# Attention kernel: the bf16 casts of a query on GpSimd, with new lists of work

**Profiler page.** The page is one execution under the profiler, slowest core; times in us unless marked ns, Lnnn a source line. Parts: engine busy times, 40 slices in busy tenths (PEclk is TensorE's granted clock), DMA queues, the critical chain, the costliest instruction groups (busy, mean ns, idle before and its releaser), DMA issues.

```text
span 1706.8 us, 29380 instructions
## 1 busy us (share of the span) xinstructions
PE 1569.7 (92%) x10491; PEld 874.2 (51%) x10604; DVE 1259.1 (74%) x2325; ACT 1015.4 (59%) x1721; POOL 496.6 (29%) x368
## 2 busy tenths in 40 slices
...
GB/s 274 319 336 234 151 24 65 38 99 25 77 42 131 23 84 36 130 33 86 64 129 93 66 53 88 96 30 74 54 120 21 83 38 135 24 84 23 126 71 83
DMA packets 176737, 160.56 MB, mean 94 GB/s; under 512 B 91722, under 2 KB 133066, under 8 KB 175570
## 3 DMA queue, kind: packets, MB, share of 16 engines
...
## 4 chain that ended last, share of the span: by engine, by line
PE 42%; issue 17%; DVE 11%; POOL 8%; ACT 4%; SPq 4%; DMA 3%; ACTq 0%; POOLq 0%; DVEq 0%
PE general L1706 8%; PE general L1587 7%; PE score_ps L1647 5%; POOL kept L1433 4%; PE score_ps L1646 4%; PE out_ps L1661 3%; PE general L1608 3%; PE out_ps L1682 3%; DVE a_lo L1523 2%; PE general L1604 2%; SPq L1085 2%; DVE q_aux L1478 2%; PE score_ps L1635 2%; PE general L1666 2%; PE out_ps L1672 2%
## 5 line engine op out<-in xcount | busy, mean ns | idle before, releaser
L1487 DVE TENSOR_REDUCE tops<-general 128x2 bf16<-128x308 f32 x1024 | 428.1, 470 | 48.5 <-PE general L1604 24.1
L1298 ACT ACTIVATE probs<-score_ps 128x512 f32<-128x512 f32 x512 | 294.8, 597 | 133.4 <-PE score_ps L1647 125.9
L1433 POOL TENSOR_TENSOR kept<-kept,inv_b 128x512 f32<-128x512 f32 x128 | 172.4, 1369 | 509.4 <-DMA inv_b<-scratch_inverses 488.0
L1474 DVE TENSOR_TENSOR q_pair<-general,q_pair 64x512 fp32r<-64x512 f32 x160 | 109.5, 684 | 163.1 <-ACT q_pair L1286 159.8
L1310 ACT ACTIVATE q_aux<-general 4x512 bf16<-4x512 bf16 x320 | 187.6, 586 | 16.9 <-PE general L1617 11.7
L1285 ACT ACTIVATE q_pair<-general 64x512 fp32r<-64x512 f32 x160 | 94.6, 591 | 133.8 <-PE general L1587 103.8
L1355 ACT ACTIVATE a_hi<-kept 128x512 fp32r<-128x512 f32 x160 | 93.5, 623 | 95.3 <-PE general L1706 60.0
L1647 PE MATMUL score_ps<-q_pair,w_pair 128*128 128x512 f32 x256 | 148.8, 586 | 0.0
L1523 DVE TENSOR_TENSOR a_lo<-kept,a_hi 128x512 fp32r<-128x512 f32 x160 | 129.3, 841 | 23.4 <-ACT a_hi L1355 22.6
L1322 ACT ACTIVATE kept<-out_ps 128x512 f32<-128x512 f32 x192 | 104.2, 595 | 70.4 <-PE general L1676 54.3
L1647 PE MATMUL score_ps<-q_pair,n_pair 128*128 128x512 f32 x256 | 144.5, 582 | 0.2 <-ACT probs L1298 0.2
...
## 6 DMA issues: line engine op xcount, KB each, us to landing
inv_b<-scratch_inverses SPq DMA_DIRECT2D x128, 256.0 KB, 4.8
...
```

Of the source, the lines that this page charges most:

```text
L1298: nc.scalar.activation(dst, score_ps[:, number % 2, :], ACT.Exp, scale=scale).then_inc(act_exp.sem, 1)
L1433: last = nc.gpsimd.tensor_tensor(tiles[i], tiles[i], (inv_b, inv_n)[n % 2][:, i, :], ALU.mult)
L1487: last = nc.vector.tensor_reduce(tops[:, n % 2, sub, 2 * pair:2 * pair + 2], src, AX_X, ALU.max)
```

**Old kernel.**

| what | value |
|---|---|
| median of 3 runs | 1703.9 us (1693.34 to 1705.22) |
| the profiled execution | 1708.63 us, span 1706.8 us |
| TensorE busy | 1569.7 us, 92% |
| VectorE busy | 1259.1 us, 74% |
| ScalarE busy | 1015.4 us, 59% |
| GpSimd busy | 496.6 us, 29% |
| VectorE, one subtraction of a query, 64x512 | 684 and 694 ns, 160 of each |
| VectorE, one reduction of a maximum, 128x308 | 470 ns, 1024 of them |
| chain that ended last | TensorE 42%, issue 17%, VectorE 11%, GpSimd 8% |

**Task.**

```python
# layers 0 and 2; everything is float32
q, k, v = x @ Wq, ctx @ Wk, ctx @ Wv            # 16 heads of 64
logits = einsum('bhqd,bhkd->bhqk', q, k) * 64 ** -0.5
logits = logits + col_bias                      # -20 * (1 - mask) at four of the keys
x = einsum('bhqk,bhkd->bhqd', softmax(logits), v).reshape(...) @ Wo + bo + x
# layers 1 and 3
xn = x * rsqrt(mean(x * x) + 1e-5) * norm_w
q, k, v = xn @ wq, ctx @ wk, ctx @ wv           # 16 heads of 16; 4 groups of keys and values
x = x + (softmax(q @ k.T * 0.25) @ v).reshape(...) @ wo
```

**Change tried.** Each query entry had two bf16 casts on VectorE, behind the two subtractions. Both are done by GpSimd now, as soon as ScalarE's copies are done, and the matmuls of the maxima wait for GpSimd. In the first four steps of the first window VectorE still casts. GpSimd waits for its latest other operation ahead of a cast, and for the cast itself behind it. The three lists have the same entries as before in another order (FIRST also holds one query more).

```diff
+        FIRST_CASTS = 4
+        pool_aux = signal("pool_aux", "query")
...
 # GpSimd
+            latest = []
+
             def do(it, what, n, k):
...
+                elif what == "query":
+
+                    if it == 0 and n < FIRST_CASTS:
+                        return
+                    wait(pool, act_query.sem, act_query.after(it, what, n, k))
+                    if latest:
+                        pool.wait_ge(*latest)
+                    t, s, j = half_of(n), slot(n), 2 * k
+                    if (it, n, k) == (0, 8, 0):
+                        pool.wait_ge(cleared, 1)
+                    nc.gpsimd.tensor_copy(q_aux[0:64, t, s, j, :], q_pair[0:64, s, j, :])
+                    nc.gpsimd.tensor_copy(q_aux[64:P, t, s, j + 1, :], q_pair[64:P, s, j + 1, :]).then_inc(pool_aux.sem, 1)
+                    wait(pool, pool_aux.sem, pool_aux.after(it, what, n, k) - 2 * FIRST_CASTS)
...
 # VectorE
                     nc.vector.tensor_tensor(q_pair[64:P, s, j, :], ps[0:64], q_pair[0:64, s, j, :], ALU.subtract)
                     last = nc.vector.tensor_tensor(q_pair[0:64, s, j + 1, :], ps[64:P], q_pair[64:P, s, j + 1, :], ALU.subtract)
                     last.then_inc(dve_query.sem, 1)
-                    nc.vector.tensor_copy(q_aux[0:64, t, s, j, :], q_pair[0:64, s, j, :])
-                    nc.vector.tensor_copy(q_aux[64:P, t, s, j + 1, :], q_pair[64:P, s, j + 1, :]).then_inc(dve_aux.sem, 1)
+                    if it == 0 and n < FIRST_CASTS:
+                        nc.vector.tensor_copy(q_aux[0:64, t, s, j, :], q_pair[0:64, s, j, :])
+                        nc.vector.tensor_copy(q_aux[64:P, t, s, j + 1, :], q_pair[64:P, s, j + 1, :]).then_inc(dve_aux.sem, 1)
...
 # TensorE, what == "max"
-                        wait(pe, dve_aux.sem, dve_aux.after(it, *query_for(n, k // 4)))
+                        if it == 0 and n < FIRST_CASTS:
+                            wait(pe, dve_aux.sem, dve_aux.after(it, *query_for(n, k // 4)))
+                        else:
+                            wait(pe, pool_aux.sem, pool_aux.after(it, *query_for(n, k // 4)) - 2 * FIRST_CASTS)
...
 # one step of ORDER, as an example of the new lists
-    rest 3, max 4 3, max 4 4, score 3 0, max 4 5, max 4 6, early 2, score 3 1, scale 3- 1, max 4 7,
-        norm 3- 1, max 5 0, score 3 2, max 5 1, low 3- 1, score 3 3, query 6 0, turn 4, split 2, max 5 2,
-        value 3 0, value 3 1, max 5 3,
+    rest 3, max 4 3, score 3 0, max 4 4, scale 3- 0, max 4 5, score 3 1, max 4 6, max 4 7, score 3 2,
+        max 5 0, max 5 1, score 3 3, value 3 0, norm 3- 0, max 5 2, max 5 3, max 5 4, low 3- 0, query 6 0,
+        turn 4, split 2, max 5 5, value 3 1, max 5 6,
```

More of the change, by code:

```diff
@@ L571 @@
 ORDER = """
[L572 to L577, removed]
@@ L585 @@
[L585 to L591, removed]
@@ L592 @@
[L592 to L611, removed]
@@ L612 @@
-    rest 15, value 14 1, scale 2 1, score 15 0, max 0+ 2, score 15 1, max 0+ 3, max 0+ 4, max 0+ 5,
-        score 15 2, max 0+ 6, score 15 3, output 2 0, norm 2 1, max 0+ 7, low 2 1, query 1+ 0, query 1+ 1,
-        turn 0+, value 15 1, output 2 1, sums 3
+    rest 0, max 1 1, score 0 0, max 1 2, max 1 3, score 0 1, max 1 4, max 1 5, max 1 6, sums 3-,
+        score 0 2, scale 2- 2, max 1 7, score 0 3, norm 2- 2, low 2- 2, query 2 0, scale 2- 3, turn 1,
+        value 0 0, value 0 1, output 2- 2, norm 2- 3, max 2 0, max 2 1,
@@ new lines @@
+    rest 1, low 2- 3, max 2 2, max 2 3, query 2 1, score 1 0, score 1 1, output 2- 3, max 2 4, max 2 5,
+        squares 1, score 1 2, score 1 3, max 2 6, max 2 7, query 3 0, query 3 1, square 1, turn 2,
+        value 1 0, value 1 1, rate 1, max 3 0, max 3 1, max 3 2, inverse 3-, early 2,
+    rest 2, score 2 0, max 3 3, max 3 4, score 2 1, max 3 5, max 3 6, max 3 7, score 2 2, score 2 3,
+        query 4 0, turn 3, value 2 0, value 2 1, max 4 0, max 4 1, max 4 2,
+    rest 3, max 4 3, score 3 0, max 4 4, scale 3- 0, max 4 5, score 3 1, max 4 6, max 4 7, score 3 2,
+        max 5 0, max 5 1, score 3 3, value 3 0, norm 3- 0, max 5 2, max 5 3, max 5 4, low 3- 0, query 6 0,
+        turn 4, split 2, max 5 5, value 3 1, max 5 6,
@@ new lines @@
+    rest 4, max 5 7, score 4 0, output 3- 0, max 6 0, turn 5, score 4 1, max 6 1, sums 0, max 6 2,
+        score 4 2, max 6 3, score 4 3, inverse 0, max 6 4, max 6 5, max 6 6,
+    rest 5, max 6 7, value 4 1, score 5 0, max 7 0, scale 3- 1, score 5 1, max 7 1, norm 3- 1, max 7 2,
+        low 3- 1, turn 6, score 5 2, scale 0 0, max 7 3, score 5 3, max 7 4, query 8 0, max 7 5,
+    rest 6, value 5 1, score 6 0, max 7 6, max 7 7, score 6 1, output 3- 1, norm 0 0, turn 7, score 6 2,
+        low 0 0, score 6 3, max 8 0, max 8 1, query 8 1,
@@ new lines @@
+    rest 7, value 6 1, score 7 0, max 8 2, max 8 3, score 7 1, score 7 2, scale 0 1, max 8 4, max 8 5,
+        max 8 6, score 7 3, output 0 0, max 8 7, norm 0 1, low 0 1, query 9 0, scale 0 2, query 9 1,
+        turn 8, value 7 1, output 0 1, scale 0 3, max 9 0,
+    rest 8, max 9 1, score 8 0, max 9 2, max 9 3, max 9 4, score 8 1, nkeys 0 0, max 9 5, norm 0 2,
+        max 9 6, score 8 2, max 9 7, score 8 3, low 0 2, query 10 0, query 10 1, nkeys 0 1, turn 9,
+        value 8 0, output 0 2, norm 0 3, max 10 0,
@@ new lines @@
+    rest 9, max 10 1, max 10 2, low 0 3, value 8 1, score 9 0, max 10 3, max 10 4, score 9 1, output 0 3,
+        score 9 2, max 10 5, max 10 6, max 10 7, nkeys 0 2, squares 3, score 9 3, query 11 0, query 11 1,
+        sums 1, turn 10, square 3, value 9 0, nkeys 0 3, value 9 1, rate 3, max 11 0, max 11 1,
+        inverse 1, max 11 2,
+    rest 10, max 11 3, max 11 4, score 10 0, score 10 1, max 11 5, score 10 2, max 11 6, max 11 7,
+        score 10 3, early 0+, query 12 0, turn 11, value 10 0, value 10 1, max 12 0, max 12 1,
@@ new lines @@
+    rest 11, max 12 2, scale 1 0, max 12 3, score 11 0, max 12 4, max 12 5, score 11 1, max 12 6, max 12 7,
+        score 11 2, max 13 0, value 11 0, max 13 1, max 13 2, score 11 3, norm 1 0, query 14 0, turn 12,
+        value 11 1, max 13 3,
+    rest 12, score 12 0, max 13 4, max 13 5, sums 2, max 13 6, max 13 7, max 14 0, score 12 1, max 14 1,
+        score 12 2, turn 13, scale 1 1, max 14 2, max 14 3, wkeys 0+ 0, max 14 4, score 12 3, inverse 2,
+        low 1 0, wkeys 0+ 1, split 0+, max 14 5, max 14 6,
@@ new lines @@
+    rest 13, value 12 1, score 13 0, max 14 7, max 15 0, score 13 1, output 1 0, turn 14, score 13 2,
+        max 15 1, score 13 3, norm 1 1, scale 2 0, max 15 2, max 15 3, low 1 1, query 0+ 0, max 15 4,
+    rest 14, value 13 1, max 15 5, max 15 6, score 14 0, score 14 1, max 15 7, output 1 1, norm 2 0,
+        score 14 2, turn 15, score 14 3, low 2 0, max 0+ 0, max 0+ 1, query 0+ 1, wkeys 0+ 2,
+    rest 15, value 14 1, wkeys 0+ 3, max 0+ 2, score 15 0, max 0+ 3, score 15 1, score 15 2, max 0+ 4,
+        max 0+ 5, max 0+ 6, scale 2 1, score 15 3, output 2 0, max 0+ 7, norm 2 1, low 2 1, query 1+ 0,
+        query 1+ 1, turn 0+, value 15 1, output 2 1, max 1+ 0
@@ L626 @@
[L626 to L653, removed]
-        query 2+ 1, turn 1+, value 0+ 0, output 2 2, norm 2 3, low 2 3, value 0+ 1,
@@ L655 @@
-    rest 1+, max 2+ 0, max 2+ 1, max 2+ 2, score 1+ 0, output 2 3, max 2+ 3, norm 3 0, score 1+ 1,
-        max 2+ 4, score 1+ 2, squares 1+, low 3 0, max 2+ 5, max 2+ 6, max 2+ 7, score 1+ 3, query 3+ 0,
-        query 3+ 1, square 1+, turn 2+, value 1+ 0, value 1+ 1, scale 3 1,
-    rest 2+, max 3+ 0, max 3+ 1, score 2+ 0, rate 1+, score 2+ 1, output 3 0, max 3+ 2, early 2+, max 3+ 3,
-        norm 3 1, max 3+ 4, low 3 1, score 2+ 2, max 3+ 5, value 2+ 0, max 3+ 6, max 3+ 7, score 2+ 3,
-        query 4+ 0, turn 3+, value 2+ 1, max 4+ 0, max 4+ 1,
@@ new lines @@
+    rest 8, score 8 0, scale 0 2, score 8 1, low 0 0, max 9 3, score 8 2, output 0 0, max 9 4, max 9 5,
+        norm 0 1, score 8 3, max 9 6, low 0 1, query 10 0, max 9 7, value 8 0, query 10 1, output 0 1,
+        norm 0 2, turn 9, low 0 2, scale 0 3, value 8 1, max 10 0, output 0 2, norm 0 3, max 10 1,
+    rest 9, max 10 2, score 9 0, low 0 3, max 10 3, max 10 4, score 9 1, max 10 5, score 9 2, output 0 3,
+        max 10 6, score 9 3, squares 3, max 10 7, query 11 0, query 11 1, turn 10, value 9 0, square 3,
+        value 9 1, rate 3, max 11 0, max 11 1, max 11 2,
@@ new lines @@
+    rest 13, value 12 1, max 14 4, max 14 5, scale 2 0, score 13 0, max 14 6, max 14 7, score 13 1,
+        score 13 2, wkeys 0+ 1, max 15 0, max 15 1, score 13 3, query 0+ 0, wkeys 0+ 2, max 15 2, turn 14,
+        value 13 1,
+    rest 14, scale 2 1, max 15 3, score 14 0, max 15 4, max 15 5, max 15 6, max 15 7, score 14 1, norm 2 0,
+        score 14 2, wkeys 0+ 3, score 14 3, max 0+ 0, max 0+ 1, turn 15, low 2 0, query 0+ 1, max 0+ 2,
+        value 14 1,
+    rest 15, output 2 0, score 15 0, score 15 1, max 0+ 3, max 0+ 4, norm 2 1, max 0+ 5, score 15 2,
```

(113 more changed lines are left out.)

108 lines of the change are left out of this document (43 added, 65 removed).

**Forecast.** The prediction took TensorE to bound the loop, with only its idle time, some 45 us, recoverable. From 1703.9 us it took 15 off, added 5 and took 3 off for head and tail: 1691 us, range 1667 to 1714.

**Outcome.** Faster: a run takes 1.5% less time than it did.

The kernel takes 1677.37 us (median of 4 runs, 1675.50 to 1677.65), the one before 1701.26 us (4 runs): a ratio of 0.9851, interval 0.9828 to 0.9874, or about 24 us less.

The account below looks back on a forecast made before the run.

Parts of the forecast that it names:

- TensorE sets the pace, and only its idle time can come back: In the loop: TensorE busy 193.26 of 200 us, so at most 6.7 us per 200, some 45 us, can return.
- The price of a cast on GpSimd, 0.65 us each: Query casts on GpSimd: estimated at 0.65 us each, adding about 200 us of work to GpSimd.
- about 50% busy in the loop: GpSimd in the loop: with the added casts it would be near 50% busy, which still fits.
- About 200 us were taken off VectorE: VectorE: nearly all 320 casts leave it, at 657 ns on average, about 200 us.
- Give back 15 us: TensorE's idle time: the wide maxima's 10.0 us wait on the cast and some waits on a late VectorE go, 15 us.
- The query comes up to 1 us sooner where GpSimd is free: Query casts: GpSimd can start as ScalarE finishes, beside the subtractions, so the bf16 query comes up to 1 us sooner.
- 5 us back, since GpSimd would meet the low parts of the attention more often: Attention's low parts on VectorE: they wait for GpSimd's operations more often, delaying output matmuls; 5 us lost.
- Head and tail 3 us: Before and after the loop: 3 us gained.
- The way to slower: GpSimd's in-order work: casts queued behind scales awaiting inverses stall TensorE, 1725 us; slower by over 1% had chance 0.14.

**Why the prediction was right in its direction and wrong in its size.**

The sum gave 13 us less, and 24 us less came. The main cause: VectorE, which works through one list in order, no longer spends 188 us on casts (160 of 518 ns and 160 of 657), so what TensorE needs of it comes sooner, and GpSimd has the bf16 query ready earlier than VectorE had; both only where no cast that TensorE needs soon stands behind a scale that waits for its inverses. The numbers that show it: with the casts on GpSimd and the old lists the kernel took 1725.6 us; with four scales moved behind queries, nothing else, 1676.1 us, as fast as the whole change (1677.4 us); with those four moves and the casts on VectorE 1703.3 us, no faster than before (ratio 0.9997). So the gain belongs to the casts, and what the new lists had to bring is that the casts are not held up. How much of it is VectorE's relief and how much the earlier query was measured in the new lists only: with the casts on VectorE they took 1752.4 us, with the casts on GpSimd but no earlier than VectorE would have them 1692.3, and with the early casts 1677.4.

- **TensorE sets the pace, and only its idle time can come back: right in the main.** Busy time nearly stayed (1569.7 and 1566.4 us) and 27.9 us of idle time went. It is no strict bound: in the two kernels with the four moves, idle time differed by 14.9 us and busy time by 13.3.
- **The price of a cast on GpSimd, 0.65 us each: right.** 613 and 612 ns measured, 186 us in all. The forecast of about 50% busy in the loop was a little high: 87.01 us of 200. About 200 us were taken off VectorE in the forecast, by one row for both casts of a pair; the first takes 518 ns and not 657, and VectorE's busy time fell by 186 us.
- **Give back 15 us: this is the step that failed, by its size.** It was read from the waits of the wide maxima for the cast (10.0 us) and a few for VectorE's other work. The loop alone became about 24 us shorter between two equal landmarks, and with the lists otherwise the same the engine of the casts was worth 27 us. The idle time before the wide maxima, from which the 15 us were read, went only from 18.2 to 17.2 us. What went was spread over the others that wait for VectorE: narrow maxima 18.5 to 6.1, output matmuls 12.2 to 3.3, transposes 7.7 to 2.3 us. When VectorE was given the same casts again, into a spare buffer, with all else as after the change, the kernel took 1776.8 us, though the query still came early. Part of that loss belongs to the new lists, which leave VectorE no room, but it shows that VectorE's load matters beyond the wait that bears the casts' name.
- **The query comes up to 1 us sooner where GpSimd is free: right, and undervalued.** By the durations it is ready 1.2 us behind ScalarE's copies instead of 2.2. When GpSimd waited for VectorE's subtractions ahead of each pair, the kernel took 1692.3 us, 13 to 15 us of the 24 lost, with VectorE just as relieved; some of that is GpSimd's other work, which came later too.
- **5 us back, since GpSimd would meet the low parts of the attention more often: wrong in sign.** These subtractions became shorter on average (841 to 772 ns; their longest grew from 1784 to 2700), and the matmuls' wait for them fell from 15.7 to 3.3 us. Most of that fall is the new lists': with them and the casts on VectorE the wait was 4.1 us already. But under equal lists the casts' move never made it worse: 15.7 to 9.5 us in the old lists (841 to 711 ns), 11.2 to 10.2 with the four moves (803 to 743), 4.1 to 3.3 in the new ones (779 to 772). The step looked at GpSimd's new work and left out that the casts themselves had been among VectorE's slow operations: 518 and 657 ns on average where their medians were 420 and 424. That the two engines hinder each other was right: casts of VectorE beside GpSimd's of the same query took 902 and 641 ns, while subtractions that read PSUM kept 684 and 694 in every kernel. The Trainium skill has a reason in "SBUF — State Buffer", "🔬 SBUF: two separate sides": an operation of VectorE in a 2-port mode, or one with two inputs in SBUF against a GpSimd operation that reads SBUF, shares one pair of ports with GpSimd under an exclusive lock, and whichever comes second blocks for the whole instruction of the other. The durations agree with it: the low part has both inputs in SBUF and reached 2700 ns, the subtractions of the query have one in PSUM and stayed at 684 and 694. No run here looked at the lock itself.
- **Head and tail 3 us: too little.** In the two profiled executions some 4 us lay ahead of the first narrow layer and 3 behind the last.
- **The way to slower was real; that its price came out is luck.** I gave 1725 us to casts queued behind scales that wait, without a sum behind the figure. The kernel with GpSimd's casts and the old lists took 1725.6 us, with 38.8 us of waits for the cast in place of 7.1. The new lists closed that way; the prediction left them unread, where a scale moved behind a query could be seen in the diff.
